# Q's bias as two fp16 rows in the cross-attention prologue, and VectorE making the sine products of the first self-attention unit

## What was changed

In the cross prologue the query bias, one fp32 row of 2048 before, is loaded on two partitions, and GpSimd splits it, chunk by chunk, into two fp16 rows (high and low, times 8). TensorE adds them with one more fp16 product at the end of each chunk's projection, in place of an fp32 product with a row of 64 ahead of it. The number of filler products is changed, and on VectorE bias_k of the first key half moves ahead of the second sum of squares. The split of the self-attention bias of half 0 moves one step earlier, to the end of the last row's step, and that of half 1 moves from the first self unit to where half 0's was. In the first self unit VectorE makes Q's sine products; ScalarE makes K's high half before Q's, and does the weight pieces of step 0 at the end of the step.

```diff
--- before.py
+++ after.py
@@ -208,10 +208,11 @@
         vpad = late[0:rows, 0:ENDS * XKV * XD].rearrange("p (r n) -> p r n", r=ENDS)
         v_last = nc.dram_tensor("v_last", [rows, ENDS, XKV * XD], F16, kind="Internal").ap()
         v_saved, cleared = sem("v_saved"), sem("cleared")
-        bq_row, spread_row = qT[0:1].rearrange("p l k b g s -> p (l k b g s)").bitcast(F32), k_sq[0:1, 0, 0:2 * P].bitcast(F32)
+        bq_raw, bq_rows = qT[0:2].rearrange("p l k b g s -> p (l k b g s)").bitcast(F32), kT[0][0:2].rearrange("p l k e -> p (l k e)")[:, 0:XH * XD]
+        spread_row, row_ones = k_sq[0:1, 0, 0:2 * P].bitcast(F32), k_sq[0:2, 0, 2 * P:3 * P]
         qn_row, kn_row = (k_sq[0:1, 1, 2 * P * n:2 * P * (n + 1)].bitcast(F32) for n in range(2))
         bv = flat(p_f)[:, XKV * XD:2 * XKV * XD]
-        bias_in, row_in, mask_in, kvb_in, kb_in, bv_in, e_loaded, setup = (sem(n) for n in ("bias_in", "row_in", "mask_in", "kvb_in", "kb_in", "bv_in", "e_loaded", "setup"))
+        bias_in, bq_row, mask_in, kvb_in, kb_in, bv_in, e_loaded, setup = (sem(n) for n in ("bias_in", "bq_row", "mask_in", "kvb_in", "kb_in", "bv_in", "e_loaded", "setup"))
         x_in = [sem(f"x_in{t}") for t in range(tiles)]
         e_hi, e_lo, e_step, e_rooted, e_vhi = (sem(n) for n in ("e_hi", "e_lo", "e_step", "e_rooted", "e_vhi"))
 
@@ -284,7 +285,7 @@
             x_of = lambda t: io["x"].rearrange("(t p) n -> p t n", p=P)[:, t, :]
             for t_ in range(2):
                 sp.dma_start(sb_x[:, t_, :], x_of(t_)).then_inc(x_in[t_], 16)
-            sp.dma_start(bq_row, spread(io["bq"], 1)).then_inc(row_in, 16)
+            sp.dma_start(bq_raw, spread(io["bq"], 2)).then_inc(bq_row, 16)
             sp.dma_start(qn_row, spread(io["qn"], 1)).then_inc(kvb_in, 16)
             sp.dma_start(kn_row, spread(io["kn"], 1)).then_inc(kvb_in, 16)
             for n in range(4):
@@ -326,6 +327,8 @@
                         sp.dma_start(v_end[i][:], v_last[j]).then_inc(end_loaded[i], 16)
 
                     if t == tiles and i == 0:
+                        sp.wait_ge(w["b_set"], 1)
+                        sp.dma_start(w["b_raw"], spread(io["a_b"][UCOLS:], 2)).then_inc(w["b_in"], 16)
                         sp.wait_ge(c_lo, rows)
                         sp.dma_start(rot, io["rope"].rearrange("p n a f -> p (n a f)")).then_inc(rot_in, 16)
                         sp.dma_start(kw, spread(io["a_kw"])).then_inc(rot_in, 16)
@@ -361,6 +364,7 @@
             pool.affine_select(out=w["ident32"][:], in_=w["ident32"][:], compare_op=ALU.not_equal, fill=1.0, base=0,
                                pattern=[[-1, P]], channel_multiplier=1).then_inc(setup, 1)
             pool.memset(spread_row, WS)
+            pool.memset(row_ones, ROW)
             pool.memset(w["minus_half"][:], -0.5).then_inc(setup, 1)
             pool.memset(w["second"][:], ROW).then_inc(w["second_set"], 1)
             pool.wait_ge(w["second_set"], 1)
@@ -393,11 +397,25 @@
                 pool.wait_ge(c_hi, j + 1)
                 pool.tensor_tensor(c_hl[j % C_RING][:, 1], c_in[j % 2][:], c_hl[j % C_RING][:, 0], ALU.subtract).then_inc(c_lo, 1)
 
+            def split_row(c):
+
+                at = slice(512 * c, 512 * (c + 1))
+                pool.tensor_scalar(bq_rows[:, at], bq_raw[:, at], w["second"][:, 0:1], None, ALU.mult).then_inc(bq_row, 1)
+                pool.wait_ge(bq_row, 16 + 3 * c + 1)
+                pool.tensor_scalar(bq_raw[:, at], bq_raw[:, at], ROW, None, ALU.mult).then_inc(bq_row, 1)
+                pool.wait_ge(bq_row, 16 + 3 * c + 2)
+                pool.tensor_tensor(bq_rows[:, at], bq_raw[:, at], bq_rows[:, at], ALU.subtract).then_inc(bq_row, 1)
+
             def prologue():
 
                 root_x(0)
                 pool.memset(p_end[:, XKV * XR:ENDS], PS)
+                pool.wait_ge(w["second_set"], 2)
+                pool.wait_ge(bq_row, 16)
+                split_row(0)
                 root_x(1)
+                for c in range(1, XKV):
+                    split_row(c)
                 low_c(0)
                 pool.wait_ge(e_hi, 1)
                 pool.tensor_tensor(e_hl[:, 1], e_in, e_hl[:, 0], ALU.subtract).then_inc(e_lo, 1)
@@ -759,10 +777,10 @@
                 weigh_first_q(3)
                 low_x(0)
                 sum_q(-1, 0)
+                dve.wait_ge(kb_in, 16)
+                bias_k(0, 0, 0)
                 sum_q(-1, 1)
                 mean_q(-1)
-                dve.wait_ge(kb_in, 16)
-                bias_k(0, 0, 0)
                 bias_k(0, 0, 1)
                 stream.low(dve, 5)
                 end_keys()
@@ -879,8 +897,11 @@
                                                  scalar=1 / PS, in1=oT[:, 0, :, b * S:(b + 1) * S],
                                                  op0=ALU.mult, op1=ALU.subtract).then_inc(o_read, 1)
 
+                    if t == tiles - 1 and i == BT - 1:
+                        split_bias(dve, w, 0)
+
                     if t == tiles and i == 0:
-                        split_bias(dve, w, 0)
+                        split_bias(dve, w, 1)
 
                     if t == tiles and i == 1:
                         dve.wait_ge(rot_in, 2 * 16)
@@ -915,18 +936,12 @@
 
                 keep_busy(pe, w["still"], bank_s[0][:], n)
 
-            def add_bias(c):
-
-                wait(pe, m_read, projs.held_before(-1, 1, f"Q{c}")[1])
-                pe.matmul(bank_m[projs.bank(-1, 1, f"Q{c}")][:], spread_row, bq_row[:, 512 * c:512 * (c + 1)], start=True, stop=False, skip_group_check=True)
-
             def first_q(c):
 
-                order = [(a, b, d) for d in range(DK) for a, b in ((0, 0), (1, 0), (0, 1))]
-                for n, (a, b, d) in enumerate(order):
-                    ins = pe.matmul(bank_m[projs.bank(-1, 1, f"Q{c}")][:], nT[:, a, d, :], w["Wq"][:, b, d, 512 * c:512 * (c + 1)],
-                                    start=False, stop=(n == len(order) - 1), skip_group_check=True)
-                ins.then_inc(m_fill, 1)
+                at = slice(512 * c, 512 * (c + 1))
+                pe.wait_ge(bq_row, 16 + 3 * (c + 1))
+                project(-1, 1, f"Q{c}", [(nT[:, a, d, :], w["Wq"][:, b, d, at]) for d in range(DK) for a, b in ((0, 0), (1, 0), (0, 1))] +
+                        [(row_ones, bq_rows[:, at])])
 
             def project_kv(t, i, name, c):
 
@@ -957,19 +972,15 @@
                 first_busy(20)
                 pe.wait_ge(setup, 5)
                 turn_x(-1)
-                pe.wait_ge(row_in, 16)
-                add_bias(0)
-                add_bias(1)
                 pe.wait_ge(t_read, turns.emptied(-1, 0, "X"))
-                first_busy(4)
+                first_busy(8)
                 pe.wait_ge(weighed, 1)
                 pe.matmul(bank_o[:, 0, :], spread_row, qn_row, start=True, stop=True, skip_group_check=True)
                 for c in range(XKV):
                     pe.wait_ge(stream.low_done, c + 1)
                     first_q(c)
                     if c < 2:
-                        first_busy(6)
-                        add_bias(c + 2)
+                        first_busy(5)
                 turn_x(0)
                 pe.wait_ge(stream.low_done, 5)
                 pe.wait_ge(c_lo, 1)
@@ -1239,7 +1250,6 @@
         def _(sp):
             sp.dma_start(w["rot"][:], io["rope"]).then_inc(rot_in, 16)
             sp.dma_start(w["bo_raw"], spread(io["a_bo"], 2)).then_inc(bo_in, 16)
-            sp.dma_start(w["b_raw"], spread(io["a_b"][UCOLS:], 2)).then_inc(w["b_in"], 16)
 
             def tile(t):
                 for n in pieces.get(t, ()):
@@ -1292,7 +1302,7 @@
                     pool.wait_ge(m_read_act, projs.emptied(t, 0, "M1"))
                     wait(pool, rot_done, u - 1)
                     heads = slice(half(u) * UH, (half(u) + 1) * UH)
-                    for a in range(2):
+                    for a in range(2) if u > 0 else ():
                         pool.tensor_tensor(qk_s[u % 2][:, 0:UH, a, :], q_f[u % 2][:, :, 1 - a, :],
                                            w["rot_q"][:, 1, heads, a * ROT:(a + 1) * ROT], ALU.mult).then_inc(c_done, 1)
 
@@ -1306,7 +1316,7 @@
                     u = t + 1
                     wait(pool, q_lo, u - 1)
                     heads = slice(half(u) * UH, (half(u) + 1) * UH)
-                    pool.tensor_tensor(flat(qk_c[u % 2][:, 0:UH]), flat(q_f[u % 2][:]), w["rot_q"][:, 0, heads], ALU.mult).then_inc(c_done, 1)
+                    pool.tensor_tensor(flat(qk_c[u % 2][:, 0:UH]), flat(q_f[u % 2][:]), w["rot_q"][:, 0, heads], ALU.mult).then_inc(c_done, 1 if u > 0 else 3)
 
                 if has(t) and t < units - 1:
                     u = t
@@ -1357,15 +1367,22 @@
                         act.wait_ge(o_rest, 2 * u + y + 1)
                         act.activation(o_of(u, 1, y), bank_o[y][:], ACT.Copy).then_inc(o_read, 1)
 
-                if has(t):
-                    u = t
+                def high_q(u):
+
                     act.wait_ge(rot_done, u + 1)
```

(28 more changed lines are left out.)

## The computation

```python
def _L0_xattn_ref(hidden_states, encoder_hidden_states, attention_mask, Wq, bq, Wk, bk, Wv, bv, Wo, qn_w, kn_w):
    q = (hidden_states @ Wq + bq).reshape(b, s, NH, HD).transpose(0, 2, 1, 3)
    k = (encoder_hidden_states @ Wk + bk).reshape(b, se, NKV, HD).transpose(0, 2, 1, 3)
...
    q = _rmsnorm(q, qn_w)
    k = _rmsnorm(k, kn_w)
...
    scores = jnp.einsum('bhsd,bhed->bhse', q, k) * scale
...
def _L0_attn_ref(x, Wq, bq, Wk, bk, Wv, bv, Wo, bo, key_weights):
    def apply_rope(t):
...
        return jnp.concatenate([x1 * cos - x2 * sin, x2 * cos + x1 * sin], axis=-1)
    q = (x @ Wq.T + bq).reshape(B, S, NUM_HEADS, HEAD_DIM).transpose(0, 2, 1, 3)
...
    q = apply_rope(q)
    k = apply_rope(k)
...
x = x + _L0_xattn_ref(_layernorm(x, axis=-1), ctx_2048, mask, ...)
x = x + _L0_attn_ref(_layernorm(x, axis=-1), ...)
x = x + _L0_ffn_ref(_layernorm(x, axis=-1), ...)
```

## Baseline

| what | value |
|---|---|
| median of 3 runs | 538.11 us (533.3 to 538.52) |
| profiled execution, time | 532.02 us |
| its span, slowest core (2) | 530.3 us, granted TensorE clock 0.942 |
| cross attention, first self unit starts | 316.7 us |
| TensorE busy | 444.7 us (84%) |
| VectorE busy | 374.6 us (71%) |
| ScalarE busy | 290.0 us (55%) |
| GpSimd busy | 277.1 us (52%) |
| granted clock 0 to 10, 10 to 20, 20 to 30 us | 0.92, 0.50, 0.73 |
| Q's chunk 0: first and second fp16 product start | 10.00 and 10.40 us |
| GpSimd, one 128x512 low half of the context (16 of them) | 1.25 us mean |
| VectorE, split of the self bias of half 1 in the first self unit | from 320.95 to 324.70 us |
| GpSimd, the two sine products of unit 0 | from 321.56, 4.27 us |
| VectorE, rotation sums of units 0 to 7 start | 328.78, 344.58, 359.87, 373.98, 388.58, 403.58, 417.68, 431.65 us |

### Its profile

The page is one execution under the profiler, slowest core; times in us unless marked ns, Lnnn a source line. Parts: engine busy times, 40 slices in busy tenths (PEclk is TensorE's granted clock), DMA queues, the critical chain, the costliest instruction groups (busy, mean ns, idle before and its releaser), DMA issues. The chain is left out here.

```text
span 530.3 us, 9260 instructions; the slowest of 8 cores (521.0 to 530.3 us)
## 1 busy us (share of the span) xinstructions
PE 444.7 (84%) x3406; PEld 265.8 (50%) x3406; DVE 374.6 (71%) x677; ACT 290.0 (55%) x755; POOL 277.1 (52%) x251
## 2 busy tenths in 40 slices
PE   8977796878988789987998788688898877889994
PEld 4324254444655445655565564455555555645542
DVE  6486889787878788585856666797989995384233
ACT  3356387744867467474756403467676765144440
POOL 2165457935559453495432315787777771305540
PEclk8588899989999799997999999899989979999998
DMA  7801610111101001000000003312223220000001
GB/s 199 282 9 60 137 66 23 39 62 61 62 2 62 21 2 42 2 22 2 9 2 1 0 1 101 99 49 84 82 61 88 56 59 1 12 1 1 1 1 40
DMA packets 18207, 25.25 MB, mean 48 GB/s; under 512 B 2409, under 2 KB 13005, under 8 KB 18017
## 3 DMA queue, kind: packets, MB, share of 16 engines
q1 hardware_dynamic: 18162, 24.66, 16.1%
HBM read 22.85 MB, written 1.80 MB: 46 GB/s over the span
## 5 line engine op out<-in xcount | busy, mean ns | idle before, releaser
L911 PE MATMUL proj<-wkv_hl,c_hl 128*128 128x512 f16 x384 | 100.1, 401 | 12.5 <-DVE v_hl L638 10.7
L911 PEld LDWEIGHTS proj<-wkv_hl,c_hl 128*128 128x128 f16 x384 | 36.8, 101 | 53.2 <-issue 22.0
L387 POOL TENSOR_SCALAR k_ms<-k_ss 128x8 f32<-128x8 f32 x16 | 3.5, 218 | 90.8 <-ACT k_sq L481 90.3
L481 ACT ACTIVATE k_sq<-k_b 128x128 f16<-128x128 f32 x128 | 37.8, 303 | 10.0 <-DVE k_b L649 10.0
L492 ACT ACTIVATE late<-turn 128x512 f16<-128x512 f32 x32 | 17.7, 595 | 42.2 <-PE turn L903 41.9
L443 POOL TENSOR_TENSOR p_f<-p_f,p_scl 128x1028 f32<-128x1028 f32 x16 | 30.4, 1901 | 18.3 <-DVE p_scl L831 18.3
L1045 PE MATMUL score<-kT,qT 128*128 128x257 f16 x192 | 27.0, 276 | 14.5 <-DVE s_min L819 7.7
L1859 POOL TENSOR_TENSOR m_h<-m_hf,m_h 128x512 f16<-128x512 f32 (+1 forms) x18 | 21.2, 1195 | 32.5 <-ACT m_h L1888 32.4
L1561 PE MATMUL a_proj<-a_wqkv,nT 128*128 128x512 f16 x144 | 36.5, 391 | 0.0
L705 DVE TENSOR_TENSOR k_n<-k_b,k_r 128x1024 f32<-128x1024 f32 x16 | 31.3, 1953 | 7.1 <-POOL k_r L389 7.1
L819 DVE CUSTOM_DVE_ANT_0 s_n<-score,mask_all 128x257 f32<-128x257 f32 x64 | 24.7, 424 | 14.7 <-PE score L1045 14.7
(11 more groups left out here) (276 smaller groups left out, 1152.0 us busy)
## 6 DMA issues: line engine op xcount, KB each, us to landing
c_in<-in_ctx SPq DMA_DIRECT2D x16, 256.0 KB, 2.6
w_stage<-in_a_Wqkv SPq DMA_DIRECT2D x6, 512.0 KB, 3.6
w_stage<-in_Wo SPq DMA_DIRECT2D x4, 512.0 KB, 5.5
w_stage<-in_a_Wo SPq DMA_DIRECT2D x4, 512.0 KB, 5.2
a_v<-v_rows SPq DMA_DIRECT2D x32, 64.0 KB, 2.0
w_stage<-in_Wq SPq DMA_DIRECT2D x3, 512.0 KB, 6.6
biases<-in_bq SPq DMA_DIRECT2D x1, 1024.0 KB, 13.3
v_rows<-a_vhl SPq DMA_DIRECT2D x16, 64.0 KB
```

The costliest lines, as they stand in the source:

```text
L481: act.activation(k_sq[:, c, k * XD:(k + 1) * XD], k_b[:, c, k * XD:(k + 1) * XD], ACT.Square, accum_out=k_ss[:, c * XKV + k:c * XKV + k + ...
L911: ins = pe.matmul(out[0:a.shape[-1], 0:b.shape[-1]], a, b, start=(n == 0), stop=(n == len(terms) - 1))
```

## Forecast, written ahead of the run

The prediction took the kernel as a chain of short stages with every engine issuing in order, priced at three places. Its terms, -1 + 2 - 5 = -4 us, gave 534.0 us, range 528 to 539.

## Timing with the edit

Run time went up by 1.0%.

The changed kernel is slower: median 539.7 us of 12 runs (536.92 to 545.63), against 533.53 us of 12 runs of the kernel before (530.9 to 557.91). The ratio is 1.0102, 95% interval 1.0056 to 1.0149, or 5.4 us of 533.5 (3.0 to 7.9).

What follows compares the result with a forecast made beforehand.

Steps and rivals of the forecast that it cites:

- Prologue: Q's projections: fp16 bias products replace 2.07 us fp32 ones, GpSimd's split delays chunk 0 about 0.9 us; 1 us gained.
- End of cross attention: Before P's low halves: another split runs at 292.9, where VectorE had only 1.09 us idle; about 2 us lost.
- First self unit: Start of self attention: VectorE's 3.7 us split goes, sines leave GpSimd, next rotation near 339.5 instead of 344.58; 5 us gained.
- The case for a slower kernel: Whole kernel: TensorE at half clock in a stage, row split twice the estimate, split at 292.9 paid fully; 542 us, chance 0.09.

## Looking back

### Why the prediction was wrong

The forecast was 534.0 us, about 4 us faster; the kernel became slower by 1.0% (interval 0.6 to 1.5%). The 4 us less give 534 only from the median of three runs, 538.11 us; with twelve runs the kernel before stands at 533.53, so the same sum would have said about 529.5, and the 539.7 measured are some 10 us from it. The main cause is GpSimd's split of Q's bias row in the prologue. With two of its three instructions left out and the rest of the change kept, the kernel is faster than before, at a ratio of 0.988 (0.984 to 0.992) where the whole change has 1.010; with the prologue of the change alone on the kernel before, the ratio is 1.014 (1.007 to 1.021), and without the prologue 0.989 (0.979 to 0.999).

- **Prologue, forecast 1 us gained: 6.2 us lost (mean of eight cores, at Q's mean square; 5.5 at the start of self attention with the new prologue alone). This step failed, in two terms.** The size: the three instructions of a split were put at 2.6 us, from a 128x512 difference of 1.25 us, with no reason given why three should cost less than three times that. Measured were 1.56, 1.48 and 1.14 us alone, 4.35 us with the gaps between them for the first chunk, and 21 us from 5.48 to 26.56 for four chunks with the root in between. The consequence: the forecast priced only the 0.9 us by which the first chunk's split would hold back root_x(1), the layer norm's second root on GpSimd (it was 3.1 us), and never followed the other three rows. Yet the diff has TensorE wait for row c ahead of all seven products of chunk c. Chunks 2 and 3 started at 21.36 and 26.66, at once behind their rows, and GpSimd's low half of the context, which the key projection needs, stood behind the last one. Behind the wait chunk 3 also ran at a granted clock near 0.5, which is about 1.2 us more.
- **What moving an instruction did to the prologue.** With the wait moved ahead of the one product that reads the row, Q's mean square came 1.3 to 1.9 us earlier, at a ratio of 1.005 (1.002 to 1.009) where the unaltered change measured beside it had 1.011 (1.004 to 1.019); with root_x(1) moved ahead of the splits it came 1.3 to 1.9 us later, at 1.018 (1.014 to 1.023). So the amount of work on GpSimd counts, more than its order. The gain that was hoped for is there once the two instructions go: Q's mean square then came 2.5 us earlier than in the kernel before, inside the forecast's 0 to 3.
- **The splits and VectorE's work stretched each other.** GpSimd's second split instruction for chunk 1 took 3.00 us, between 12.01 and 15.01, while VectorE made two low halves until 13.66; 1.48 us behind that is 15.14. The Trainium skill's page "SBUF — State Buffer" (Who interferes with whom) says that a VectorE instruction with two SBUF inputs contends with a GpSimd instruction that reads SBUF, by an exclusive lock. This trace agrees for that pair, with 3.00 us against 1.48 alone. For norm_x, which has one tensor input, it shows something milder: 0.79 us beside the split against 0.41 before, a stretch and not a full block.
- **End of cross attention, forecast 2 us lost: 1.7 us** (1.8 with the later parts of the change alone on the kernel before). The added split took 2.8 us where there was 1.1 us idle. Right.
- **First self unit, forecast 5 us gained: 3.5 us by unit 1's rotation, 4.8 us by the feed-forward part.** The first sum came 8.4 us after the start of self attention instead of 11.4, a gain of 3.0 where 2.8 was forecast; the sines took 1.28 us as forecast (1.3). Unit 1 was said to be bound by GpSimd afterwards; in the trace VectorE's chain still ends it, 1.7 us behind the cosines (343.16 to 344.85). The size of 5 us leaned on the slowest core, where units 0 and 1 stood 15.8 us apart; the mean core had 14.6, and after the change 14.0.
- **Feed-forward part, not in the forecast: 3.7 us more in the profiled execution.** Four cores ran from 472 us at a granted clock of 0.81 and took 9 us longer there than the four at 1.00; in a second profile of the same kernel two cores did, from 365 us on. None of the eight profiled cores before did, nor any of the 40 in the five altered kernels. That the time is that of the slowest core makes such a core count in full. Three more executions of the unaltered change, in which no core took over 533.7 us and so probably none had that clock, were only 2.3 to 3.5 us above the kernel before, and the two parts timed alone add up to 0.3% (-1.1 and +1.4), not to the 1.0 and 1.1% of the whole, though the intervals are too wide to call that gap certain. The comparison of the kernels with and without the two split instructions gives 2.2% of the time before, or 12 us, and 8.6 us of it were already there at the start of the feed-forward part, so about 3 us may be this: an estimate. Whether the change brings the low clock on stays open, with two profiles of it.
- **The case for a slower kernel.** The forecast named one, at 542 us: a row split at twice the estimate, together with TensorE at half clock in a stage and the split at the end of cross attention paid in full. The first came (5.1 us for each chunk against 2.6), yet the case got a chance of 0.09 and lay outside the range. Its 542 us lie near the measured 539.7, but it too counted neither the rows that chunks 2 and 3 wait for nor the feed-forward part, so that nearness is in part luck. An instruction form that no row of the trace prices, put ahead of the first wait of a chain, deserved more than that.

### What to carry to other kernels

Before work goes to an idle engine, add up the whole of it, on that engine's own rows for that number of columns, and compare the sum with the time at which its last reader needs it; an idle time of 14 us on GpSimd (7.3 to 21.1 us in the kernel before) did not hold 20 us of splits. A semaphore wait belongs ahead of the one instruction that reads the data, and a change in three places should be timed in three pieces: here two together gained 1.1% and the third alone took 1.4%. And one profile of a kernel on eight cores is one draw: the slowest core alone had units 0 and 1 of self attention 15.8 us apart, the mean of the cores 14.6.

### What the runs showed of the hardware

- On GpSimd a 2x512 fp32 instruction costs as much as one over 128 partitions: 1.14 us for the difference on 2 partitions, 1.14 us for the context's difference on 128 (26.53). The Trainium skill's page "GPSIMD Engine Reference" (Performance versus the Vector engine) has 4497 ns for an fp32 sum of 2048 columns, from which an estimate for 512 columns is 1.12 us; the trace agrees with 1.14. The same page of the Trainium skill (Engine selection) calls one-input instructions roughly line-rate; here multiplying by a scalar, with one tensor input, took 1.48 and 1.56 us, longer than the two-input difference, and that measurement decides for these forms.
- VectorE, too, pays by columns: in the kernel before, the same two-input instruction, scalar_tensor_tensor to fp16, took 0.41 us over 2x256 elements (at 320.39) and 0.41 us over 128x256 (at 326.10).
- Granted clock of 0.81, neither of TensorE's two levels (1.2 and 2.4 GHz): it came on pairs of neighbouring cores, 0 and 1 with 4 and 5 in one execution from 472 us, 6 and 7 in another from 365 us, while the other pair of the die stayed at 1.00 from 476 to 516 us. The Trainium skill's page "TensorE: Matmul & The Clock Gate" (Seeing it yourself) puts a clock of 13/16, or 0.81, down to a peak-current limiter that takes a whole die. The level agrees; the extent does not, as these traces have half a die at it for over 40 us, and here the measurement decides.
